# Router logits in the value matmuls, query and key in matmuls of 256 columns, w1 in eight loads

### What does this kernel compute?

```python
xn = layernorm(x)
s = attn0(xn)                     # qkv, rope, rmsnorm of q and k, causal softmax, out projection
g = silu(xn @ ternary(weight).T * alpha + bias)
x = x + s * g
xn = layernorm(x)
q, k, v = xn @ Wq.T, xn @ Wk.T, xn @ Wv.T
s = causal_softmax(q @ k.T * 1024 ** -0.5) @ v @ Wo.T + bo
probs = softmax(xn @ router_w.T)  # 8 experts
w, chosen = top_k(probs, 2)
for e in range(8):
    h = xn @ w1[e].T
    y = (h[:, 256:] * silu(h[:, :256])) @ w2[e].T
    out = out + y * sum(w * (chosen == e))
x = x + s * silu(out)
```

### What does the change do?

- Each value matmul has all 136 columns of w_vr (128 of Wv, 8 of the router) as its moving operand. The values are made in three tasks of 3, 3 and 2 tiles instead of two of 4; the third takes the place of the route task. VectorE reads each with two copies, one to v_all, one to logits.
- A query or key half task is one matmul of 256 columns instead of two of 128.
- w1 is loaded in eight pieces of 256 KB, one every six chunks of the seventh batch, instead of in one load of 2 MB at the start of the sixth.

```diff
-PROJECT_AT, TURN_AT, QUERY_AT, KEY_AT, VALUE_AT, ROUTE_AT = (0, 4), (9, 25), (13, 29), (17, 33), (21, 37), 41
+PROJECT_AT, TURN_AT, QUERY_AT, KEY_AT, VALUE_AT = (0, 4), (9, 25), (13, 29), (17, 33), (21, 37, 41)
+VALUE_TILES = (range(0, 3), range(3, 6), range(6, 8))
...
-                if n == 5 * GC:
-                    sp.wait_ge(added, HALVES * B)
-                    sp.wait_ge(saved, 32 * B)
-                    sp.dma_start(gate[:].rearrange("p (e i) -> p e i", e=E), a["w1"]).then_inc(env["experts_loaded"], 16)
+                if bb == 6 and off % 6 == 4:
+                    e = off // 6
+                    sp.dma_start(gate[:, e * 2 * I:(e + 1) * 2 * I], a["w1"][:, e]).then_inc(env["experts_loaded"], 16)
...
-                nc.vector.tensor_copy(vdst[:, u * CT:(u + 1) * CT],
-                                      ps_m.rearrange("p (t g d) -> p t g d", t=CT, g=HG)).then_inc(middle_read, 1)
-
-            def keep_logits(c):
-                dve.wait_ge(middle_ps, task(c, "route") + 1)
-                nc.vector.tensor_copy(logits[:, c * TILES:(c + 1) * TILES, :],
-                                      ps_m[:, 0:TILES * E].rearrange("p (t e) -> p t e", e=E)).then_inc(middle_read, 1)
+                tiles = VALUE_TILES[u]
+                made = ps_m[:, 0:len(tiles) * (C + E)].rearrange("p (t c) -> p t c", c=C + E)
+                nc.vector.tensor_copy(vdst[:, tiles[0]:tiles[-1] + 1],
+                                      made[:, :, 0:C].rearrange("p t (g d) -> p t g d", g=HG)).then_inc(values_kept, 1)
+                nc.vector.tensor_copy(logits[:, c * TILES + tiles[0]:c * TILES + tiles[-1] + 1, :],
+                                      made[:, :, C:C + E]).then_inc(values_kept, 1)
+                dve.wait_ge(values_kept, 2 * (len(VALUE_TILES) * c + u + 1))
+                dve.sem_inc(middle_read, 1)
...
-            def query(c, u, i):
-                return nc.tensor.matmul(ps_m[:, i * P:(i + 1) * P], w_q[:], xnT[u][:, i * P:(i + 1) * P], start=True, stop=True)
...
-            def route(c, u, i):
-                for t in (2 * i, 2 * i + 1):
-                    ins = nc.tensor.matmul(ps_m[:, t * E:(t + 1) * E], xnT[t // CT][:, t % CT * P:(t % CT + 1) * P],
-                                           w_vr[:, C:C + E], start=True, stop=True)
+            def query(c, u, k):
+                half = slice(2 * P * k, 2 * P * (k + 1))
+                return nc.tensor.matmul(ps_m[:, half], w_q[:], xnT[u][:, half], start=True, stop=True)
...
+            def value(c, u, k):
+                tiles = VALUE_TILES[u]
+                split = (len(tiles) + 1) // 2
+                for t in tiles[:split] if k == 0 else tiles[split:]:
+                    at = (t - tiles[0]) * (C + E)
+                    ins = nc.tensor.matmul(ps_m[:, at:at + C + E], xnT[t // CT][:, t % CT * P:(t % CT + 1) * P], w_vr[:],
+                                           start=True, stop=True)
                 return ins
```

More of the change, by code:

```diff
@@ L1010 @@
 TASK_ORDER = [("project", 0), ("project", 1), ("turn", 0), ("query", 0), ("key", 0), ("value", 0), ("turn", 1), ("query", 1),
-              ("key", 1), ("value", 1), ("route", 0)]
+              ("key", 1), ("value", 1), ("value", 2)]
 def task(c, name, u=0):
@@ L1077, in attention @@
         place_step, shifted, grown_ready = sem("place_step"), sem("shifted"), sem("grown_ready")
-        chosen_ready = sem("chosen_ready")
+        chosen_ready, values_kept = sem("chosen_ready"), sem("values_kept")
         router = Router(nc, env, sb)
@@ L1179, in _ @@
             sp.wait_ge(inv_stored, 16 * NB)
+            sp.wait_ge(env["experts_loaded"], 16 * E)
             sp.wait_ge(env["second_loaded"], 16 * len(second))
@@ L1403, in _ @@
                             split(c, 1, u)
+                    for u in range(len(VALUE_TILES)):
                         if at == VALUE_AT[u] + 2:
                             keep_values(c, u)
-                    if at == ROUTE_AT + 2:
-                        keep_logits(c)
                 if n == SOFTMAX_AT:
@@ L1487, in route @@
-            def route(c, u, i):
-                for t in (2 * i, 2 * i + 1):
-                    ins = nc.tensor.matmul(ps_m[:, t * E:(t + 1) * E], xnT[t // CT][:, t % CT * P:(t % CT + 1) * P],
-                                           w_vr[:, C:C + E], start=True, stop=True)
-                return ins
-            def run_task(c, name, made, u, first):
-                if first:
+            def query(c, u, k):
+                half = slice(2 * P * k, 2 * P * (k + 1))
+                return nc.tensor.matmul(ps_m[:, half], w_q[:], xnT[u][:, half], start=True, stop=True)
@@ new lines, in key @@
+            def key(c, u, k):
+                half = slice(2 * P * k, 2 * P * (k + 1))
+                return nc.tensor.matmul(ps_m[:, half], w_k[:], xnT[u][:, half], start=True, stop=True)
+            def value(c, u, k):
[5 more added lines that the diff above has]
+                                           start=True, stop=True)
+                return ins
@@ L1497, in run_task @@
+            def run_task(c, name, made, u, k):
+                if k == 0:
                     pe.wait_ge(middle_read, task(c, name, u))
-                ins = made(c, u, 0 if first else 2)
-                ins = made(c, u, 1 if first else 3)
-                if not first:
+                if made in (project, turn):
+                    made(c, u, 2 * k)
+                    ins = made(c, u, 2 * k + 1)
+                else:
+                    ins = made(c, u, k)
+                if k == 1:
@@ L1512, in middle_tasks @@
                         if at == PROJECT_AT[u] + k:
-                            run_task(c, "project", project, u, k == 0)
+                            run_task(c, "project", project, u, k)
                         if at == TURN_AT[u] + k:
-                            run_task(c, "turn", turn, u, k == 0)
+                            run_task(c, "turn", turn, u, k)
                         if at == QUERY_AT[u] + k:
-                            run_task(c, "query", query, u, k == 0)
+                            run_task(c, "query", query, u, k)
                         if at == KEY_AT[u] + k:
-                            run_task(c, "key", key, u, k == 0)
+                            run_task(c, "key", key, u, k)
+                for u in range(len(VALUE_TILES)):
+                    for k in range(2):
                         if at == VALUE_AT[u] + k:
[L1521 to L1524, removed]
+                            run_task(c, "value", value, u, k)
             for n in range(CHUNKS_ALL + LAG):
@@ L2023, in _ @@
             dve.sem_inc(y_ps, 3)
-            dve.wait_ge(experts_loaded, 32)
+            dve.wait_ge(experts_loaded, 16 * (E + 1))
             def step(n, j, lags):
```

### Where does the old version spend its time?

One profiled execution on the slowest core, in us unless ns is written; L12 is line 12 of the kernel. 1 busy time (PEld: TensorE's weight loads), 2 busy tenths in 40 slices (PEclk: granted clock), 3 DMA queues, 4 the chain that ended last, 5 costly groups with the idle time before them and its releaser, 6 DMA issues. The chain is left out here.

```text
span 858.1 us, 17684 instructions
## 1 busy us (share of the span) xinstructions
PE 717.4 (84%) x6256; PEld 371.1 (43%) x6256; DVE 340.2 (40%) x894; ACT 629.6 (73%) x663; POOL 393.0 (46%) x559
## 2 busy tenths in 40 slices
PE   1888588889999999999999798888888529999941
PEld 0444223334444444444444333333333128999941
DVE  5899500015323412432341246121222015666648
ACT  2222499999999897999989589999999515555611
POOL 2255433335234322523432223777777505666655
PEclk9999979999999998999999889999999859999966
DMA  7044324343444246243313513324322166232237
GB/s 182 0 171 174 145 96 147 141 132 124 139 138 129 77 156 185 89 137 122 110 57 134 182 57 108 97 87 138 97 85 90 43 174 183 80 93 78 77 103 191
DMA packets 73471, 101.82 MB, mean 119 GB/s; under 512 B 10273, under 2 KB 48930, under 8 KB 73136
## 3 DMA queue, kind: packets, MB, share of 16 engines
q1 hardware_dynamic: 67168, 90.48, 34.0%
q0 software_dynamic: 4352, 8.53, 2.9%
q10 hardware_dynamic: 1872, 1.79, 0.9%
HBM read 59.06 MB, written 42.22 MB: 118 GB/s over the span
## 5 line engine op out<-in xcount | busy, mean ns | idle before, releaser
L1258 ACT ACTIVATE probs_a<-psum 128x1536 f32<-128x1536 f32 x384 | 525.7, 1567 | 41.1 <-PE psum L1445 41.0
L1199 POOL TENSOR_SCALAR_AFFINE_SELECT probs_a<-probs_a 128x512 f32<-128x512 f32 (+1 forms) x320 | 167.9, 549 | 302.4 <-ACT probs_a L1258 302.3
L1462 PE MATMUL psum<-probs_a,v_hi 128*32 128x512 f32 (+3 forms) x2048 | 228.8, 531 | 1.8 <-POOL probs_a L1199 1.2
L1445 PE MATMUL psum<-q_op,k_op 32*128 32x512 f32 (+3 forms) x1536 | 189.0, 415 | 49.0 <-ACT probs_a L1258 39.1
L1445 PEld LDWEIGHTS psum<-q_op,k_op 32*128 32x128 f32 x1536 | 94.9, 186 | 209.1 <-ACT probs_a L1258 160.9
L1281 DVE COPY ctx_out_a<-psum 128x512 f32<-128x512 f32 x32 | 22.1, 692 | 250.2 <-PE psum L1462 250.2
L1985 POOL DMA_INDIRECT y<-y_e,xs_e x72 | 74.8, 1038 | 66.5 <-ACT y_e L2014 35.8
L1462 PE MATMUL psum<-probs_a,v_lo 128*32 128x512 f32 (+3 forms) x1024 | 89.7, 445 | 0.3 <-POOL probs_a L1199 0.2
L2062 PE MATMUL psum<-xsT_e,w_up_e 128*128 128x128 f32 x576 | 80.9, 285 | 1.5 <-ACT xsT_e L2001 1.3
L2062 PEld LDWEIGHTS psum<-xsT_e,w_up_e 128*128 128x128 f32 x576 | 71.9, 196 | 5.9 <-ACT xsT_e L2001 2.1
L1462 PEld LDWEIGHTS psum<-probs_a,v_hi 128*32 128x32 f32 x2048 | 47.7, 110 | 60.3 <-issue 39.9
(11 more groups left out here) (180 smaller groups left out, 675.4 us busy)
## 6 DMA issues: line engine op xcount, KB each, us to landing
q_op<-q_parts SPq DMA_DIRECT2D x64, 256.0 KB
k_op<-k_parts SPq DMA_DIRECT2D x128, 128.0 KB
slots<-empty_row SPq DMA_DIRECT2D x12, 396.0 KB, 3.5
xs_e<-slots SPq DMA_DIRECT2D x18, 264.0 KB, 2.9
ctx<-ctx_out_a SPq DMA_DIRECT2D x128, 36.0 KB
q_parts<-parts_q_f SPq DMA_DIRECT2D x8, 512.0 KB, 3.1
k_parts<-parts_k_f SPq DMA_DIRECT2D x8, 512.0 KB, 2.8
q_parts<-parts_q_a SPq DMA_DIRECT2D x16, 256.0 KB, 3.2
```

The lines of the kernel that those rows point to most:

```text
L1199: ins = nc.gpsimd.affine_select(out=v, in_=v, compare_op=ALU.is_ge, fill=0.0, base=0, pattern=[[0, n], [1, P]], channel_multiplier=-1)
L1258: nc.scalar.activation(probs[:, at:at + EXP_BANKS], ps_s[n % SBUFS], ACT.Exp, scale=scale[n // (B * GC)]).then_inc(exp_done, 1)
L1445: ins = nc.tensor.matmul(ps_s[n % SBUFS][:, i, col:col + w], head(k_op[(bb * HG + g) % OPS], j, kt * P, P), head(q_op[(bb * HG + g) % OPS] ...
L1462: ins = nc.tensor.matmul(ps_o[32 * j:32 * j + 32, q0 - half * CH:q0 - half * CH + w], v[:, kt, j, :], probs[:, (G * s + j) % SLOTS, col:co ...
```

### What were the times without the change?

| | |
|---|---|
| median of 3 runs | 859.68 us (859.39 to 866.35) |
| the profiled execution | 859.79 us, span 858.1 us |
| TensorE busy | 717.4 us (84%) |
| ScalarE busy | 629.6 us (73%) |
| VectorE busy | 340.2 us (40%) |
| GpSimd busy | 393.0 us (46%) |
| the exponentials (L1258) | 384, 525.7 us, 1567 ns each |

### What did the forecast say?

It took TensorE to set the pace from 197 to about 505 us. From 859.7 us it took 11 for TensorE's work and 8 for the w1 stall, giving 841 us, range 833 to 851.

### Did it help?

New time over old: 0.976, so faster.

The changed kernel takes 841.64 us (median of 4 runs, 840.29 to 843.32), the kernel before 863.01 us beside it (859.39 to 868.31). The ratio is 0.976, with a 95% interval of 0.9733 to 0.9788. The profiled executions have spans of 840.5 and 858.1 us.

The account below looks back on a forecast made before the run.

Parts of the forecast that it names:

- TensorE sets the pace in the middle: From 197 to about 505 us TensorE, busy 71.5 of 75 us, bounds; work taken from it saves nearly its own length.
- 11 of 13 us: Middle batches: net 13 us less TensorE work, of which ScalarE's waits let perhaps 11 reach the time.
- The route tasks: Middle, four batches: dropping two route half tasks a batch, about 1.0 us each until the next work, saves 8 us.
- the third value task: Middle batches: six value half tasks instead of four put back 0.6 us.
- Query and key, 6 us: Middle batches: two passes of 256 columns replace four records, saving 0.18 us in each of 32 half tasks, 6 us.
- the 0.81 us in the second batch: A wait of an earlier batch, 0.81 us, expected to stay after the change.
- The w1 stall, 8 us: Behind the 2 MB load issued at 472.7 us, VectorE and TensorE wait and the clock falls; removing this is worth 8 us.
- 5 us for the stall and 4 for the clock: The w1 part's two terms: the stall at 5 us, the slow clock until about 500 us at 4.
- the pieces are harmless in the seventh batch: The eight pieces fall where ScalarE alone is full; each is an eighth of the load, and nobody waits for it.

### Why the time was right, and some of its steps were not

**The main cause.** Two parts of the change made the kernel faster, both shown alone. With the router's eight columns carried in the value matmuls, and nothing else changed, the kernel before went from 861.94 to 852.32 us (ratio 0.9857, 95% interval 0.9799 to 0.9916). With w1 moved alone, it went from 861.94 to 855.0 us (0.9925, 0.9887 to 0.9962), and putting w1 back in the changed kernel cost 8.0 us (849.59 against 841.64). The third part, query and key in matmuls of 256 columns, did nothing that could be measured alone (861.61 us, ratio 0.9983). The three ratios multiply to 0.9766, and the whole change measured 0.976, 841.64 us. This agreement is no close check: by the medians the three parts add up to 16.9 us, while the changed kernel lies 20.3 us below the same 861.94. The forecast was 841 us in a range of 833 to 851.

**That TensorE sets the pace in the middle** was right. Merging the values and logits took 1.5 us of TensorE's work out of each of four batches at the full clock. An undisturbed batch fell by as much, from 73.46 to 71.96 us, and to 71.8 with the wide query and key matmuls as well. All of the saving came out, where the forecast let 11 of 13 us through. Where there is no middle work, ScalarE stayed full (70.00 of 70 us).

**The route tasks were forecast at 8 us, less 0.6 for the third value task.** The 8 us were right: a route half task of eight records took 0.99 us until the next work, 7.9 us for eight of them at the full clock. The 0.6 was too small. The value half tasks took 4 x 0.64 us a batch before, and 2 x 0.66 + 4 x 0.43 us after, so the third task put back 1.9 us in four batches. Two more records cost 0.23 us, so by estimate about 0.2 us of each half task does not depend on the number of its matmuls, and cutting the same tiles into more half tasks pays it more often. Net 6.0 us instead of 7.4.

Within a half task, a matmul of eight columns was no cheaper than one of 128. The weight loads of one route half task of the kernel before (PEld, the weight loads; start, us, records):

```profile
259.62 0.97 PEld L1489 LDWEIGHTS psum<-w_vr,xnT_a 128*128 128x128 f32 x8 [0.41 <-issue]
```

A single one of them lasts 0.19 us, so they start 0.11 us apart, (0.97 - 0.19) / 7. The four loads of a value half task took 0.52 us and start 0.11 us apart as well. Both kinds load the same 128 columns of weights. The Trainium skill, "TensorE: Matmul & The Clock Gate", section "LDWEIGHTS (loading the stationary operand)", makes the time of a weight load a matter of its columns, P / 1.2 ns or 107 ns for 128; the 0.11 us between the starts agree with a weight load as the floor of the eight-column matmuls.

**Query and key, 6 us, was the step that failed.** The price of a pass of 256 columns was taken from the probability products, whose 256-column matmuls follow each other at 0.46 us for eight records. But those run as four column tiles of 32, each with a weight load of 32 columns; they are not the price of a pass through the whole array. In the changed kernel the key half task took 0.70 us with two records of 256 columns, before 0.71 with four of 128. From 128 to 256 columns a float32 matmul with full 128x128 weights cost in proportion to its columns here, and halving the number of matmuls saved 0.01 us of 0.64. Alone, the wide matmuls left an undisturbed batch at 73.38 us against 73.46. The Trainium skill, same page, section "Back-to-back issue gap", lists 134 cycles for 128 columns and 262 for 256, nearly double. The trace agrees in the ratio, 0.64 us from the start of four records to the next work against 0.63 for two, but not in the size: 134 cycles at 2.4 GHz are 56 ns, and a record of 128 columns took 0.16 us here on average. The measured size decides.

**The gain of TensorE's work therefore came out at 6.6 us** (four batches of 1.65), not the 11 that were forecast. What filled part of the gap in the profiled executions is what the forecast let stand: it expected a wait such as the 0.81 us in the second batch to stay. That wait and the slow clock after it were worth 3.0 us beyond the 1.65, and both were gone in the changed kernel. They were gone from the second batch with the values merged alone, too (72.10 us against 76.48).

**The w1 stall, 8 us**, was right in place and near in size. The load of 2 MB was issued 0.9 us ahead of the store of the context, and the load of the denominators can't be issued before that store has landed; it went out 8.28 us after the start of the store's issue, against 3.55 us in the changed kernel. VectorE waited 10.4 us for it, with the copy of the values queued behind, and TensorE 4.99 us for that copy. The granted clock was 0.50, that is 1.2 of 2.4 GHz, from 486.5 us, within that wait, to about 500 us. The sixth batch of the attention, in which this lies, took 78.02 us before and 68.84 with w1 moved alone, 9.2 us less; putting w1 back in the changed kernel made it 8.6 us longer (67.59 to 76.17). Over the whole kernel the medians moved by 6.9 and 8.0 us. The forecast's own terms, 5 us for the stall and 4 for the clock, add up to 9, of which it took 8. Where the load stands is most of it: the same 2 MB in the same batch, but issued behind the denominators' load, cost 3.1 us there instead of 8.6 (844.89 us in all). The Trainium skill, "DMA: Bandwidth & Descriptors", section "Queues, rings and completion order", says that each DMA engine consumes the descriptors of a ring in their order; SyncE's wait of 4.7 us for the store behind w1 agrees with it.

**That the pieces are harmless in the seventh batch** was right, and one uncut load there would have done as well: 843.39 us, with the denominators 8.61 us late and nothing waiting for them.

**Chance had a share.** In the profiled executions the changed kernel reached the middle 2.3 us later than the kernel before, on unchanged work. Over eight profiled kernels that point lies between 199.65 and 203.80 us, with no relation to what they changed, so single spans don't compare better than to some 4 us. The two latest had half clock there, at about 104 us, for 20.4 us, the kernel before for 13.7. The kernel before itself stood at 863.01 us beside the changed one, not at the 859.68 that the forecast started from. So the gain was 21.4 us by these medians and 17.6 between the profiled executions, against 19 forecast. The forecast had 6 us too much for query and key, 1.4 too much for the route tasks less the third value task, and 2 too little for what reaches the time; it had not counted the disturbed second batch, 3.0 us. That the median came out within a microsecond is these errors offsetting each other.

**What stays open.** In three kernels with route tasks (the one before, and those with the pieces or the wide matmuls alone) the clock fell to half in a middle batch for some 3 to 10 us, four times in all, and each time route half tasks had just run. Three times TensorE had waited 0.66 to 0.99 us before them. The fourth time, in the second batch of the kernel with the wide matmuls alone, its longest pause in the 10 us ahead was 0.32 us, so such a wait is not needed. Nor does a wait of this size bring the clock down by itself: the kernel with the merged values alone waited 1.01 us in its third batch, which cost the batch about 1 us, and the changed kernel waited 0.96 us behind its last value task, both at the full clock. That points to the matmuls of eight columns, but no run isolated them, and why one batch is hit and not the next is open. Waits of 1.75 us and more were followed by the half clock in merged kernels too. The kernel before spread from 859.33 to 867.30 us in 19 executions, the changed one from 840.29 to 843.32 in four; a differing number of such stretches would fit, but the slow executions' traces were not kept.

### What carries over to other kernels?

Take the price of a matmul from a row with the same shape of weights and the same tiling: matmuls on parts of the array say nothing of a full one. A few extra columns in a matmul that already loads the weights are nearly free (0.66 us for four records of 136 columns against 0.64 for 128), a matmul of its own for them is not. Count what a further task costs even where the matmuls stay the same: here two half tasks more a batch put back 0.47 us. A large transfer is cheap where nothing on the pacing engine waits behind it: before moving or cutting it, look for what the queue's owner must see landed before it can issue the next load. And compare busy times only at the same granted clock: a group's sum that holds slow stretches overstates the work.

### What was unexpected of the hardware?

- Eight columns cost what 128 cost, in float32 with 128x128 weights: in both cases the weight loads start 0.11 us apart.
- The granted clock fell in the middle of dense work, once route half tasks had run: the product that had taken 1.06 us took 1.94. The wide matmuls alone, in the third batch (TensorE's timeline):

```profile
407.33 1.20 PE L1491 MATMUL psum<-w_vr,xnT_a 128*128 128x8 f32 x8 [0.66 <-DVE v_all L1366]
...
409.18 1.94 PE L1462 MATMUL psum<-probs_a,v_hi 128*32 128x512 f32 x8
```

  A pause of the same size did not bring it down elsewhere. The changed kernel, behind its last value task, with the clock at 1.00 from 484 to 500 us:

```profile
485.86 0.51 PE L1446 MATMUL psum<-q_op,k_op 32*128 32x512 f32 x3 [0.96 <-ACT probs_a L1259]
```

- While the clock was at half rate TensorE set the pace alone: in the changed kernel with w1 as before, ScalarE was busy 1.45 of 4.00 us from 480 to 484 us.
